# Four layers of a graph network on one core: the edge features of the last sum copied into step order in DRAM during the first layer, and two of four comparisons built on ScalarE

### What does this kernel compute?

```
src, dst, edge_attr (106250 x 64)             # sorted by dst, one loop per node
# layer 3
deg       = segment_sum(1, dst)
loop_attr = segment_sum(edge_attr, dst) / max(deg, 1)
xl, xr, ee = x @ Wl + bl, x @ Wr + br, eattr @ We        # 4 heads of 32
score = einsum(leaky_relu(xl[src] + xr[dst] + ee), att)
ex    = exp(score - segment_max(score, dst)[dst])
alpha = ex / segment_sum(ex, dst)
out   = segment_sum(alpha * xl[src], dst) + bias
# then a norm over the nodes, relu, residual, layernorm
```

### Which lines change?

A new DRAM tensor holds the edge features in step order. `first_layer`'s SyncE program fills it: nine times per turn it loads four tile numbers and issues four DRAM to DRAM copies of 32 KB. `weighted_pass` reads a group's 128 KB from there with one DMA on SyncE's queue, behind the group's `rows` DMA, instead of four on ScalarE's. ScalarE, which now loads no registers and issues no DMAs there, builds two of the four `hot` matrices as relu(1 - |drel - n|); VectorE compares the other two. The table of tile numbers is lengthened by one group and zeroed there. The branch for general inputs, which these data do not take, gets the same copies as a pass of their own.

```diff
+ORDER = -(-(TURNS3 * NG3) // HALF_TILES)        # 9
+STEP_GROUPS = ORDER * HALF_TILES                # 225
+def order_edges(s, g, a, regs, G, sem):
+    s.load(regs, g.t[0:1, bass.ds(G * GS, GS)])
+    t = [s.snap(r, min_val=0, max_val=ET - 1) for r in regs]
+    for k in range(GS):
+        s.dma_start(g.ea_steps[bass.ds(G * GS + k, 1), :, :].rearrange("o e w -> (o e) w"),
+                    a["ea"][bass.ds(t[k], 1), :, :].rearrange("o e w -> (o e) w")).then_inc(sem, 16)
 # first_layer, SyncE, in each half turn behind the load of keys
+                        for c in range(i * (ORDER // 2), ORDER if i else ORDER // 2):
+                            order_edges(s, g, a, regs, it * ORDER + c, s_eo)
 # weighted_pass, SyncE, behind the rows of group G
+                        wait(s, s_o, G - NG + 1)
+                        s.dma_start(val[:, c, :, F + 2 * HEADS:FX],
+                                    g.ea_steps[bass.ds(G * GS, GS), :, :].rearrange("k e w -> e k w")).then_inc(s_ea[c], 16)
 # weighted_pass, ScalarE
-                        s.load(regs, g.t[0:1, bass.ds(G * GS, GS)])
-                        t = [s.snap(r, min_val=0, max_val=ET - 1) for r in regs]
                         wait(s, s_o, G - NG + 1)
-                        for k in range(GS):
-                            s.dma_start(val[:, c, k, F + 2 * HEADS:FX], a["ea"][bass.ds(t[k], 1), :, :]...).then_inc(s_ea[c], 16)
                         s.activation(val[:, c, :, F:F + 2 * HEADS], exm[...], ACT.Copy).then_inc(s_ex, 1)
+                        wait(s, s_hotA, G)
+                        for k in range(GV, GS):                     # GV = 2
+                            ins = s.activation(apart[:, (k - GV) * P:(k - GV + 1) * P], g.iota_n[:, :], ACT.Abs, scale=-1.0,
+                                               bias=g.drel[:, bass.ds(G * GS + k, 1)])
+                        ins.then_inc(s_apart, 1)
+                        wait(s, s_apart, G + 1)
+                        s.activation(hot[:, c, GV:GS, :].rearrange("p k n -> p (k n)"), apart[:, :], ACT.Relu,
+                                     scale=-1.0, bias=1.0).then_inc(s_hotA, 1)
 # weighted_pass, TensorE
                         wait(t, s_hot, G + 1)
+                        wait(t, s_hotA, G + 1)
 # weighted_pass, VectorE
-                        v.tensor_tensor(hot[:, c, :, :], bc_mid(g.iota_n[:, :], GS),
-                                        bc_last(g.drel[:, bass.ds(G * GS, GS)], P), ALU.is_equal).then_inc(s_hot, 1)
+                        v.tensor_tensor(hot[:, c, 0:GV, :], bc_mid(g.iota_n[:, :], GV),
+                                        bc_last(g.drel[:, bass.ds(G * GS, GV)], P), ALU.is_equal).then_inc(s_hot, 1)
```

More of the change, by code:

```diff
@@ L164, in _ @@
                 p.memset(g.ones[:, :], 1.0).then_inc(s_init, 1)
+                p.memset(g.t[:, SPX:], 0).then_inc(s_init, 1)
                 p.memset(padc[:, 0:P], 0).then_inc(s_init, 1)
@@ L170, in _ @@
                 p.memset(g.ident[:, :], 0.0).then_inc(s_init, 1)
-                p.wait_ge(s_init, 11)
+                p.wait_ge(s_init, 12)
                 p.affine_select(out=g.ident[:, :], in_=g.ident[:, :], compare_op=ALU.not_equal, fill=1.0,
@@ L183, in _ @@
             def _(s):
-                s.wait_ge(s_init, 11)
+                s.wait_ge(s_init, 12)
                 s.dma_start(ct[EF:EF + 2, :], padc[:, :]).then_inc(s_padded, 16)
@@ L220, in _ @@
             def _(s):
-                s.wait_ge(s_init, 10)
+                s.wait_ge(s_init, 12)
                 s.dma_start(g.x[:, 0:NT - 1, :], a["x"][0:(NT - 1) * P, :].rearrange("(t p) f -> p t f", p=P)
@@ L232, in _ @@
                 s.dma_start(g.T[:, :], g.trow[0:SPX].unsqueeze(0)).then_inc(s_Tl, 16)
-                s.dma_start(g.t[:, :], g.erow[0:SPX].unsqueeze(0)).then_inc(s_Tl, 16)
+                s.dma_start(g.t[:, 0:SPX], g.erow[0:SPX].unsqueeze(0)).then_inc(s_Tl, 16)
                 s.dma_start(g.xp[:, F:2 * F].rearrange("(t p) f -> p t f", p=P), sgn[:, :, :]).then_inc(s_pos, 16)
@@ L239, in _ @@
             def _(t):
-                t.wait_ge(s_init, 12)
+                t.wait_ge(s_init, 13)
                 t.wait_ge(s_v, V_CNT)
@@ L264, in _ @@
                 v.wait_ge(s_dst, 48)
-                v.wait_ge(s_init, 12)
+                v.wait_ge(s_init, 13)
                 v.wait_ge(s_x, 32)
@@ L900, in _, with order_pass @@
                 turns(v, body, HALF_TILES)
+ORDER = -(-(TURNS3 * NG3) // HALF_TILES)
[6 more added lines that the diff above has]
+                    a["ea"][bass.ds(t[k], 1), :, :].rearrange("o e w -> (o e) w")).then_inc(sem, 16)
+def order_pass(nc, g, a):
+    with ExitStack() as ctx:
+        s_ea = Memory(nc, ctx).sem("s_ea_order")
+        with nc.Block() as block:
+            @block.sync
+            def _(s):
+                regs = [s.alloc_register(f"o{j}") for j in range(GS)]
+                turns(s, lambda it: order_edges(s, g, a, regs, it, s_ea), STEP_GROUPS)
+                s.wait_ge(s_ea, 16 * GS * STEP_GROUPS)
 def first_layer(nc, g, a):
@@ L939, in first_layer @@
         s_cnt, s_cv = m.sem("s_cnt"), m.sem("s_cv")
+        s_eo = m.sem("s_eo")
         pe = Events(m.sem("s_peb"), ["xT", "h1", "h1T", "h2", "h2T", "cls", "yT", "x12"])
@@ L972, in _ @@
                     s.dma_start(to, of).then_inc(s_w, 16)
+                regs = [s.alloc_register(f"ob{j}") for j in range(GS)]
                 def body(it):
@@ L979, in body @@
                             bass.ds((it * 2 + i) * (HT * P), (HT + 2) * P)].partition_broadcast(P)).then_inc(s_kb[i], 16)
+                        for c in range(i * (ORDER // 2), ORDER if i else ORDER // 2):
+                            order_edges(s, g, a, regs, it * ORDER + c, s_eo)
                 turns(s, body, HALF_TILES)
+                s.wait_ge(s_eo, 16 * GS * STEP_GROUPS)
                 for i in range(2):
@@ L2450, in weighted_pass @@
         s_ea = [m.sem(f"s_ea4{i}") for i in range(NG)]
+        GV = 2
+        apart = m.sb("apart4", [P, (GS - GV) * P])
+        s_apart, s_hotA = m.sem("s_apart4"), m.sem("s_hotA4")
         s_hot = m.sem("s_hot4")
@@ L2487, in _ @@
             def _(s):
-                regs = [s.alloc_register(f"t4{j}") for j in range(GS)]
                 def body(it):
@@ L2492, in body @@
                         G, c = it * NG3 + q, q % NG
-                        s.load(regs, g.t[0:1, bass.ds(G * GS, GS)])
-                        t = [s.snap(r, min_val=0, max_val=ET - 1) for r in regs]
                         wait(s, s_o, G - NG + 1)
-                        for k in range(GS):
-                            s.dma_start(val[:, c, k, F + 2 * HEADS:FX], a["ea"][bass.ds(t[k], 1), :, :].rearrange("o p w -> p (o w)")
-                                        ).then_inc(s_ea[c], 16)
                         s.activation(val[:, c, :, F:F + 2 * HEADS], exm[:, GS * q:GS * (q + 1), :, bass.ds(it, 1)].rearrange("p c k o -> p c (k o)"),
                                      ACT.Copy).then_inc(s_ex, 1)
+                        wait(s, s_hotA, G)
[6 more added lines that the diff above has]
+                                     scale=-1.0, bias=1.0).then_inc(s_hotA, 1)
                 turns(s, body, TURNS3)
@@ L2508, in body @@
                         wait(t, s_hot, G + 1)
+                        wait(t, s_hotA, G + 1)
                         wait(t, s_val, G + 1)
-                        t.wait_ge(s_ea[c], 64 * (slot(it, q) + 1))
+                        t.wait_ge(s_ea[c], 16 * (slot(it, q) + 1))
                         wait(t, s_out, (G - 1) * GS)
@@ L2683, in build @@
     g.rows = dram("xl_of_steps", (SPX, P, F))
+    g.ea_steps = dram("edge_rows_of_steps", (STEP_GROUPS * GS, P, DE))
     with ExitStack() as ctx:
@@ L2690, in build @@
         g.T = m.sb("T", [1, SPX], I32)
-        g.t = m.sb("t", [1, SPX], I32)
+        g.t = m.sb("t", [1, STEP_GROUPS * GS], I32)
         g.iota_n = m.sb("iota_n", [P, P])
@@ L2727, in build @@
                         general_tables(nc, g, a)
+                        order_pass(nc, g, a)
                         for q in range(DH // F):
```

### What does the profiler show before the change?

How to read it: one execution, slowest core, us unless ns; L and a number is a source line. 1 busy time by engine, 2 the same in 40 slices (tenths; PEclk the granted TensorE clock), 3 DMA queues, 4 the chain that set the end, 5 groups by cost and what they waited for, 6 DMA issues and landing times. The chain is left out here.

```text
span 5893.6 us, 89741 instructions
## 1 busy us (share of the span) xinstructions
PE 4011.4 (68%) x17170; PEld 2633.9 (45%) x17171; DVE 3584.3 (61%) x11586; ACT 1285.5 (22%) x3616; POOL 2887.2 (49%) x2883
## 2 busy tenths in 40 slices
PE   0466666666577777674997995889998883555531
PEld 0355555555333333332554663555555552444421
DVE  5788888888655655654333115545454546888846
ACT  0243334343222222220000001222222221000020
POOL 1566666666277777772000000577777771333300
PEclk9755555555677777776998996555555555999955
DMA  6466666666312111123886661566666663555520
GB/s 130 148 195 194 195 196 199 200 199 195 103 58 59 51 59 59 51 59 81 200 199 178 193 206 42 157 176 176 176 177 176 176 173 59 142 142 143 142 76 22
DMA packets 1037793, 820.28 MB, mean 139 GB/s; under 512 B 539459, under 2 KB 945586, under 8 KB 1024056
## 3 DMA queue, kind: packets, MB, share of 16 engines
q1 hardware_dynamic: 787472, 600.56, 34.3%
q0 software_dynamic: 98672, 176.74, 11.8%
q10 hardware_dynamic: 151592, 42.33, 3.4%
HBM read 578.48 MB, written 167.05 MB: 126 GB/s over the span
## 5 line engine op out<-in xcount | busy, mean ns | idle before, releaser
L2087 POOL DMA_INDIRECT ring<-xl_rows,idx x896 | 892.5, 996 | 1283.7 <-DVE idx L2166 1009.0
L378 POOL DMA_INDIRECT ringa<-x_sign_pos,idxa x880 | 890.2, 1012 | 434.5 <-issue 275.5
L964 POOL DMA_INDIRECT edge_counts<-cntb,placeb x850 | 844.0, 993 | 349.6 <-issue 257.0
L2159 PE MATMUL zps<-We,eaT 64*128 64x128 f32 x1792 | 710.8, 498 | 0.0
L440 PE MATMUL sela<-hota,endsa 128*128 128x128 f32 x1760 | 404.0, 401 | 335.9 <-ACT endsa L405 314.4
L2157 PE MATMUL zps<-xr,hotT 128*128 x2688 | 454.0, 301 | 145.0 <-ACT hotT L2139 78.4
L2513 PE MATMUL ops<-val,hot 128*128 128x200 f32 x1792 | 364.1, 347 | 263.1 <-DVE out L2532 165.3
L440 PEld LDWEIGHTS sela<-hota,endsa 128*128 128x128 f32 x1760 | 346.2, 293 | 417.2 <-DVE acc L500 318.1
L2189 DVE TENSOR_TENSOR z<-zps,ring 128x512 f32<-128x512 f32 x224 | 154.9, 691 | 604.2 <-PE zps L2159 513.9
L2159 PEld LDWEIGHTS zps<-We,eaT 64*128 64x128 f32 x1792 | 447.3, 309 | 164.6 <-issue 148.2
L2480 POOL TENSOR_TENSOR val<-rows,val 128x512 f32<-128x512 f32 x224 | 235.3, 1050 | 493.4 <-ACT val L2499 493.4
(11 more groups left out here) (337 smaller groups left out, 6245.1 us busy)
## 6 DMA issues: line engine op xcount, KB each, us to landing
edge_counts<-zeroa SPq DMA_DIRECT2D x55, 1568.0 KB
matd<-edge_counts SPq DMA_DIRECT2D x12, 6272.0 KB
posb<-edge_keys SPq DMA_DIRECT2D x50, 1216.0 KB
dstb<-dst_in_tile SPq DMA_DIRECT2D x112, 512.0 KB
xl_of_steps<-ring SPq DMA_DIRECT2D x224, 256.0 KB
rows<-xl_of_steps SPq DMA_DIRECT2D x224, 256.0 KB
reseta<-resets SPq DMA_DIRECT2D x110, 512.0 KB
eaT<-in_eaT SPq DMA_DIRECT2D x896, 32.0 KB
```

The costliest lines, as they stand in the source:

```text
L378: p.indirect_dma_start(out=ring[:, k, :], out_offset=None, in_=table, in_offset=bass.IndirectOffsetOnAxis(ap=idx[:, k:k + 1], axis=0)).the ...
L964: p.indirect_dma_start(out=g.M.rearrange("d s -> (d s)").unsqueeze(1), out_offset=bass.IndirectOffsetOnAxis(ap=place[:, i, k:k + 1], axis= ...
L2087: p.indirect_dma_start(out=ring[:, c, k, :], out_offset=None, in_=g.xl_rows[0:N, :], in_offset=bass.IndirectOffsetOnAxis(ap=idx[:, q * GS ...
L2159: ins = t.matmul(zk, eaT[:, c, k, :], g.We[:, :], start=False, stop=True)
```

### How fast was the old version?

| item | value |
|---|---|
| median of 3 runs | 5897.64 us |
| profiled execution, its own time | 5895.44 us |
| its span | 5893.6 us |
| VectorE busy over the span | 3584.3 us (61%) |
| TensorE busy over the span | 4011.4 us (68%) |
| ScalarE busy over the span | 1285.5 us (22%) |
| GpSimd busy over the span | 2887.2 us (49%) |
| first comparison of the weighted pass starts, last starts | 4997.9 us, 5607.8 us |
| first indirect write of the first layer starts, last starts | 1595.7 us, 2705.1 us |

### What was expected?

VectorE was taken to bound the weighted pass by its busy time: 90 to 109 us won over 224 groups, less some for register loads and 0 to 10 us for copies, giving 5805 us, range 5772 to 5850 us.

### Faster or slower?

The kernel needs nearly the same time, 0.49% less.

The changed kernel takes 5869.26 us (median, 5865.74 to 5874.06) against 5897.89 us: ratio 0.9951, interval 0.9936 to 0.9965. It is 28.6 us faster; 93 us were forecast.

A forecast was written before the change was run, and what follows sets the result against it.

The forecast's parts named there:

- Faster, by the weighted pass: Whole kernel: work taken from the weighted pass makes it faster, chance 0.92, against 0.03 for no change and 0.05 for slower.
- Two loops abreast, both have to be relieved: Weighted pass: VectorE and ScalarE's queue both come round in 2.68 us, so relieving only one would gain little.
- ScalarE's new work fits under VectorE's: Weighted pass: ScalarE, with two Abs and a Relu, takes 1.5 to 1.8 us, so VectorE stays the bound.
- A group of 2.25 to 2.35 us, so 90 to 109 us: Weighted pass: VectorE's halved comparison and additions make up a group; 224 groups save 0.40 to 0.49 us each.
- the register load: Weighted pass: the additions' register loads, hidden under the comparison, may now show; some unsized amount was taken off the gain.
- The comparison, halved: Weighted pass: VectorE keeps half of its 0.97 us comparison, counted as 0.49 us a group.
- The copies in the first layer cost 0 to 10 us: First layer: copies add 29 MB of reads and as many of writes beside GpSimd's indirect writes, allowed 0 to 10 us.
- The fear that they would crowd those writes: First layer: copies delay each of 850 indirect writes by 0.15 us, costing 128 us, for a time of about 5930 us.

### Why was the prediction wrong: the loads under the comparison became the bound?

The main cause: in each group of four steps of the weighted pass VectorE's own instruction stream must dispatch the comparison, load four tile numbers into registers (0.344 us), work out addresses and pass two waits before the first addition can start. From the start of a group's last addition to the start of the next group's first that takes 0.98 us (0.88 us with no comparison there at all), and before the change the full comparison, held up by GpSimd, stretched it only to 1.18 us. So halving the comparison could win 0.2 us a plain group (one without a turn's end) and no more. Even the full comparison fits under the stream when it is left alone: with all four comparisons back on VectorE the groups that met no hold-up took the same 0.98 us. With the tile numbers loaded once ahead of the loop the kernel ran at 0.9781 of the kernel before, where the change itself ran at 0.9951, and the stretch fell to 0.62 us.

- **Faster, by the weighted pass.** Right in direction: 28.6 us were won by the medians. The two traces differ by 21.3 us, 18.8 us of it between the first and last addition of that pass.
- **Two loops abreast, both have to be relieved.** Borne out for ScalarE: with the edge rows moved but all comparisons on VectorE the ratio was 1.0009; with half the comparison moved to ScalarE and the edge DMAs left there it was 1.0332; with both it is 0.9951. VectorE relieved without new work for ScalarE was not run. But the loops were less equal than the forecast read them: in the trace before, ScalarE's queue has one gap of over 0.1 us in the whole pass, while VectorE, nearly always busy, spent part of its comparison waiting.
- **ScalarE's new work fits under VectorE's.** Right: 1.3 us from its copy to the end of its Relu, below the estimate of 1.5 to 1.8 us, and TensorE's wait for edge rows is gone from the list of waits.
- **A group of 2.25 to 2.35 us, so 90 to 109 us.** This step failed. The sum added VectorE's busy times, 0.49 and 1.87 us, as if they were the bound. The term that was mis-sized is the register load: it was named, with "some" taken off, and it costs 0.36 us a plain group (0.98 us between additions with it, 0.62 us without). There is a slip as well: against 2.68 us before, that group saves 0.33 to 0.43 us and not 0.40 to 0.49 us, so 74 to 96 us, which is still far from the result. A plain group takes 2.49 us: of the 0.55 us by which the comparison shrank (0.97 to 0.42 us), 0.19 us reached the group. At 224 groups that is 43 us, of which the pass shows 18.8 us, as more groups were held up. With the load gone the plain group took 2.12 us and the pass 2.21 us a group, a little under where the sum had put it.
- **The comparison, halved.** The 0.97 us that were halved were not its own length. These lines of the kernel before show GpSimd's multiplication, which runs on into the comparison of 0.97 us that starts at 5203.12 us, and a comparison that is left alone:

```profile
5202.49 1.05 POOL L2480 TENSOR_TENSOR val<-rows,val 128x512 f32<-128x512 f32 x1 [1.62 <-ACT val L2499]
...
5007.17 0.68 DVE L2539 TENSOR_TENSOR hot<-iota_n,drel 128x512 f32<-128x512 f32 x1
```

Left alone the full comparison took 0.68 to 0.70 us, and the rest was waiting for GpSimd's multiplication: of 221 comparisons between additions in that trace 214 overlap one, with a median of 0.97 us, and the other seven take 0.68 to 0.69 us. After the change most run in 0.42 us, but some still take up to 1.32 us, and those groups cost: with GpSimd's multiplication halved the ratio went from 0.9951 to 0.9917, some 20 us. The prediction had no such term.
- **The copies in the first layer cost 0 to 10 us.** Right: the indirect writes there span 1113.4 against 1109.4 us, and over all traces 1108.6 to 1114.1 us with the copies against 1108.6 and 1109.4 us without, so no cost stands clear of the scatter. The fear that they would crowd those writes, at 0.15 us each, did not come true; the writes' median stayed at 969 ns.

The traces account for 21 us (spans of 5893.6 and 5872.3 us) and the timed medians for 28.6 us, because the profiled execution of the changed kernel was the slowest of its four, 5874.06 us against a median of 5869.26 us, and that of the kernel before, 5895.44 us, lay below its median of 5897.89 us. What stays open is why the held-up groups became more: the starts of multiplication and comparison shifted against each other, and no run fixed them.

### What carries over to other kernels?

When an engine looks fully busy, also add up what its instruction stream has to do between two instructions: register loads, address instructions, dispatch, waits. If that sum stands just under the instruction that is to be shortened, only the difference can be won. Here the stream took 0.98 us of the 1.18 us, and the loads would first have to go: loaded once, they freed 99 us of the pass. Moving them to where the stream waits anyway would keep the sums right, but was not run. And before an instruction is halved on paper, look for the same shape left alone: here 0.97 us of busy time held only 0.68 us of work.

### What did the runs show of the hardware that was not expected?

- An addition whose address comes from a loaded register starts 0.504 us after the one it waits for; with the additions addressed from the loop's counter, 0.396 us. The address instruction (57 ns in the trace, and gone where the spacing is 0.396 us) runs behind the wait, so it lengthens a chain of dependent additions by 0.108 us each, though they are busy 0.361 us in both.
- VectorE's comparison, with both operands in SBUF (the on-chip memory), and GpSimd's multiplication hold each other up: 0.42 us became 1.30 us where the comparison started 0.03 us behind the multiplication, and multiplications of 1.05 us took up to 1.33 us. The additions, with one operand in PSUM (the memory of TensorE's results), took 0.35 to 0.37 us throughout. The Trainium skill, in "SBUF — State Buffer", section "SBUF: two separate sides", says that whichever of a VectorE instruction with two SBUF inputs and a GpSimd instruction that reads SBUF starts first holds the pair of ports they share for its whole length, while the other is blocked. The trace agrees: the comparison's 1.30 us is what was left of the multiplication, 1.02 us, and then 0.28 us, most of its own 0.42 us.
